# Last layer of a four-layer network: attention and expert loop in one block, keys and values projected first, first attentions' maxima 15 heads ahead

## The chip, the cores and the metric

The kernel runs on one core of one Trainium2 chip. Its time is the device time of one execution in microseconds (us), the median of the runs made. Engines are named as in the profile: PE (TensorE matmuls) and PEld (its weight loads), DVE (VectorE), ACT (ScalarE), POOL (GpSimd), SP (SyncE, which issues most transfers). Each engine works through its own instructions in order and waits on semaphores that others raise.

## The reference

Eight sequences of 256 tokens, width 128, and a context of 512 rows for each go through four layers; each adds an attention over the context and then a feed-forward part to `x`.

```python
x = x + L0_xattn(layernorm(x), ctx)    # 16 heads of depth 8, softmax over 512 keys
x = x + L0_ffn(layernorm(x))           # 16 experts of 64, top 4, and a shared one
x = x + L1_xattn(layernorm(x), ctx)    # x W1 + mean(ctx) W2 + b
x = x + L1_ffn(layernorm(x))           # 7 gated experts, top 1, and a shared one
x = x + L2_xattn(layernorm(x), ctx)    # 16 heads, causal: token t sees context rows 0..t
x = x + L2_ffn(layernorm(x))           # 8 gated experts, top 2
x = x + L3_xattn(layernorm(x), ctx)    # one head of depth 128, biases
# L3_ffn: 64 experts, each relu(x keys_e) values_e with keys, values 128 x 128
sel_val, sel_idx = top_k(sigmoid(x @ expert_sel.T), 4)
out = sum over the 4 chosen e of  sel_val_e * relu(x @ keys_e) @ values_e
return x + out
```

## The kernel before

`x` stays on the chip as 16 tiles of 128 tokens, two to an example. Each phase is a `Block`: one instruction stream for each engine, and all engines meet at its end before any begins the next.

**The attentions with 16 heads** (`attention_phase`, layer 0 and, with `causal`, layer 2). Softmax maxima need the logits first with queries on partitions: PE makes them (`logits_qk`, L863 or L858), DVE takes the maximum (`maximum`, L668 or L663). The maxima of a group g of 8 heads are split into bf16 parts by POOL (`split_max`, L495 to L504), transposed by PE (`turn_max`, L927), copied by ACT (`keep_max`, L755) and written by two transfers into three extra rows of the stacked queries (`aug_in`, L411). With them PE makes the logits anew with keys on partitions (`logits_kq`, L885 or L879), ACT takes exponentials (L728 or L726), in layer 2 POOL cuts the diagonal (L525), and PE multiplies by the values (`weigh_v`, L903). Loop `i` runs over 8 examples, `h` over 16 head steps; in step (i, h) PE does `logits_kq` of head h and `logits_qk` of the head that `logits_slot` names. That head is 16 - LAG = 13 heads further on, and before the loop 13 heads of maxima are made alone. In one step of each turn stand also: projection of keys at h = 1 and queries at h = 2 of example i + 2, `turn_max(i, 1)` at h = 4 (needed at h = 8), values at h = 5, `turn_o(i - 1)` at h = 9, `project_o` at 10, `add_to_x` (DVE) at 11, and `turn_max(i + 1, 0)` at h = 12 (needed at h = 16), which first waits for `x_done`, the end of `add_to_x`. All of these use one bank, `misc`. SP issues in a fixed order: `aug_in(i, 1)`, context, the parts of keys and queries of i + 2 to DRAM (`parts_out`), their return stacked (`stack_in(i + 2, 0)`, L405), `aug_in(i + 1, 0)`, `stack_in(i + 2, 1)`.

**Layer 3** is two blocks. `layer3_attention` loops over the examples b. PE's order in a turn: `turn(b)` (probabilities transposed, L1775), `turn_x(b+1)` (L1760, waits for DVE's `pre_scale`), `project(b+1)` with keys (L1746), values (L1750) and queries (L1753), `weigh(b)` (L1783), a routing transpose (L1546), `find_logits(b+1)` (L1768), routing ranks (L1604), `project_out(b)` (L1789), routing logits (L1560). DVE's: copies of the transposed probabilities (L1945), scaling, bias, `keep_v(b+1)` (L1881, waits for the values), `dve_pick(b-2)` (L1574 to L1592), `maxima(b+1)` (L1887), `dve_place(b-2)` (ends in L1619, the row positions), `combine(b+2)` (L1897, adds layer 2's expert rows), `add_to_x(b)`, statistics, `pre_scale(b+2)`. POOL issues indirect transfers: `gather(b+2)`, four of L1978, fetches layer 2's rows, and `pool_scatter(b-2)`, eight of L1629, writes normalised rows into the experts' regions in DRAM. After the turns DVE makes the tables (`dve_table`, `dve_packed`, to L1687). Then the block ends, and `experts_phase` opens one whose 32 steps load four tiles of rows from SP (L2312) and POOL (L2347), transpose (L2384), multiply by keys (L2405) and values (L2415) and store (L2316). SP and POOL begin it with a wait for `scattered`, that is for the last scattered row to have landed. Then POOL gathers 64 times (L2137) and DVE adds each into `x` (L2148). `end_phase` is a block of its own: one transfer of all of `x` (1024 KB, L2514).

Of the kernel before, what the change touches and what calls it, by code (L numbers as in the profile page):

```python
# [29 lines left out]
ds = bass.ds  # L30

P = 128
B = 8
# [51 lines left out]
class Core:  # L85


    def __init__(self, nc, ctx):
        self.nc, self.ctx = nc, ctx
# [162 lines left out]
def attention_phase(c, layer, arg):  # L252
# [9 lines left out]
    with Phase(c, tag) as ph:  # L262
# [16 lines left out]
        attn = sb("attn", [P, TPB, P], F32)  # L279
# [64 lines left out]
        def stacked(stack_of, src, p, g, par):  # L344

            slots_of = src[p, :, 64 * par:64 * par + 64, :].rearrange("s (d j) k -> s d j k", d=D)[:, :, 4 * g:4 * g + 4, :]
            return stack_of[64 * par:64 * par + QROWS, p, 4 * g:4 * g + 4, :], slots_of
# [9 lines left out]
        LAG = 3  # L357
# [8 lines left out]
        with nc.Block() as block:  # L366
# [97 lines left out]
            def _(pool):  # L464
# [98 lines left out]
                for i in range(B):  # L563
# [3 lines left out]
                    for h in range(1, H + 1):  # L567
# [4 lines left out]
                        if h == LAG - 1:  # L572
                            split_max(chain, i, 1)
# [5 lines left out]
                        if h == LAG + 7 and i + 1 < B:  # L579
                            split_max(chain, i + 1, 0)  # L580

            @block.vector
            def _(dve):
# [86 lines left out]
                def normalise(b, g):  # L670
# [7 lines left out]
                    reach(dve, turned_o, b)  # L678
                    nc.vector.tensor_tensor(attn[:, :, :].rearrange("q t (h d) -> q t h d", h=H)[:, :, 4 * g:4 * g + 4, :], sums[:, :, :, 0:D],
# [21 lines left out]
                for i in range(B):  # L701
                    for h in range(1, H + 1):
# [8 lines left out]
                        if h == 11 and i > 0:  # L711
                            add_to_x(i - 1)
# [5 lines left out]
            def _(act):  # L718
# [89 lines left out]
                for i in range(B):  # L808
                    for h in range(1, H + 1):
# [10 lines left out]
                        if h == LAG + 1:  # L820
                            keep_max(i, 1)
                        if h == 5 and i + 1 < B:
                            keep_v(i + 1)
                        if h == 9 and i > 0:
                            keep_o(i - 1)
                        if h == LAG + 9 and i + 1 < B:
                            keep_max(i + 1, 0)
# [5 lines left out]
            def _(pe):  # L833
# [97 lines left out]
                def turn_o(b):  # L931
                    reach(pe, norm_done, GROUPS * (b + 1))
                    for t in range(TPB):
                        last = nc.tensor.transpose(misc[:, P * t:P * t + P], attn[:, t, :], c.ident[:, :])
# [20 lines left out]
                def program(masked):  # L955
# [3 lines left out]
                    for h in range(H - LAG):  # L959
# [7 lines left out]
                        if h == 8:  # L967
# [9 lines left out]
                    for i in range(B):  # L977
                        for h in range(1, H + 1):
# [19 lines left out]
                            if h == LAG + 1:  # L998
# [6 lines left out]
                            if h == 9 and i > 0:  # L1005
# [5 lines left out]
                            if h == LAG + 9 and i + 1 < B:  # L1011
# [437 lines left out]
class Routes3:  # L1449


    def __init__(self, c, ph, arg):
# [41 lines left out]
        self.counted, self.table_done, self.table_in = sem("r_counted"), sem("r_table_done"), sem("r_table_in")  # L1494
        self.turn_bank, self.logit_bank, self.rank_bank, self.count_bank = c.bank[1], c.bank[0], c.bank[2], c.bank[4]
# [140 lines left out]
    def dve_table(self, dve):  # L1636
# [33 lines left out]
        v.tensor_copy(self.owner[:, 0:quarters], self.owner_row[:, 0:quarters])  # L1670
        v.tensor_copy(self.first_pair[:, :], self.first_mix[:, :])
# [18 lines left out]
def layer3_attention(c, arg, routes):  # L1690
# [3 lines left out]
    with Phase(c, "a3_") as ph:  # L1694
# [29 lines left out]
        with nc.Block() as block:  # L1724
            @block.sync
            def _(sp):
# [10 lines left out]
                routes.rows_from_columns(sp)  # L1737

            @block.tensor
            def _(pe):  # L1740
                def project(b):
# [9 lines left out]
                    last.then_inc(proj_v, 1)  # L1751
                    pe.wait_ge(pre_kept, b + 1)
# [42 lines left out]
                project(0)  # L1795
                find_logits(0)
                for b in range(B):
                    turn(b)
                    if b < B - 1:
                        turn_x(b + 1)  # L1800
                        project(b + 1)
                    weigh(b)
                    if b >= 1:
                        pe.wait_ge(full_q, min(b + 2, B))
                        routes.pe_turn(pe, b - 1)
                    if b < B - 1:
                        find_logits(b + 1)
# [3 lines left out]
                    project_out(b)  # L1811
# [7 lines left out]
                routes.pe_count(pe)  # L1819

# [769 lines left out]
```

## Time and profile before

| | us |
|---|---|
| median of 3 runs (lowest, highest) | 1374.17 (1372.29, 1382.35) |
| the profiled execution | 1377.46 |
| its span in the trace | 1375.8 |
| mean granted PE clock | 0.779 of 2.4 GHz |

The page gives the busy time of each engine, the span in 40 slices, the transfer queues, the chain of work that ended last, and the costliest groups of instructions. A busy share is an average over very different stages, so the rows that count here are those of single stretches. A granted clock of 1.00 is 2.4 GHz and 0.50 is 1.2 GHz; a value between is a mix in time.

### The profile page before, as it was taken

To read this page: it belongs to the slowest core of one execution; us is meant where nothing else is said; L and a number is where in the kernel's file an instruction comes from. 1 tells how busy PE (TensorE), PEld (TensorE's weight loads), DVE (VectorE), ACT (ScalarE), POOL (GpSimd) and SP (SyncE) were. 2 spreads that over 40 slices of the span, in tenths; PEclk is the share of its full clock that TensorE was granted. 3 is DMA by queue.
4 is the path that set the end of the run, shared out by engine and by line. 5 is a ranking of instruction groups with operands and counts; after the bars stand their busy time and mean duration, and the time that the engine had idled before them with its cause. 6 is when DMAs were issued, how large, how long until landed. Compare 5 with 4: busy or idle time off the path is not lost. (4 is left out here: it accounts for less than half of the span.)

```text
span 1375.8 us, 22317 instructions
## 1 busy us (share of the span) xinstructions
PE 936.7 (68%) x6791; PEld 599.5 (44%) x6791; DVE 699.0 (51%) x2387; ACT 466.1 (34%) x977; POOL 478.7 (35%) x754
## 2 busy tenths in 40 slices
PE   3799998769978279954778973079967664199200
PEld 2233333244656159842333322079954443198100
DVE  5688888353233324345566534024436878466222
ACT  2378887641221112212455442012214443044000
POOL 2433340016510130042545431700022476543475
PEclk8599999968975589985677565589988876599655
DMA  6254562379999728513344310168841111277212
GB/s 207 66 174 150 170 198 90 108 305 419 419 379 408 303 93 234 160 45 96 128 138 145 122 63 11 51 199 239 234 141 45 46 58 40 62 210 209 71 53 68
DMA packets 122954, 218.63 MB, mean 159 GB/s; under 512 B 14714, under 2 KB 87180, under 8 KB 112980
## 3 DMA queue, kind: packets, MB, share of 16 engines
q1 hardware_dynamic: 111556, 196.71, 42.4%
q0 software_dynamic: 9216, 18.89, 4.7%
q10 hardware_dynamic: 2064, 1.57, 0.4%
q8 instruction: 60, 0.98, 0.3%
q14 instruction: 58, 0.48, 0.1%
HBM read 100.33 MB, written 116.39 MB: 158 GB/s over the span
## 5 line engine op out<-in xcount | busy, mean ns | idle before, releaser
L668 DVE TENSOR_REDUCE a_neg_max<-bank 128x1 f32<-128x512 f32 x256 | 163.0, 684 | 45.2 <-PE bank L863 43.2
L728 ACT ACTIVATE wb<-bank 128x512 f32<-128x512 f32 x256 | 145.2, 599 | 47.0 <-PE bank L885 46.5
L663 DVE CUSTOM_DVE_ANT_0 bank<-bank,a_tri 128x128 f32<-128x128 f32 (+1 forms) x256 | 84.4, 389 | 61.2 <-PE bank L858 60.5
L2384 PE MATMUL bank<-ident,e_xs 128*128 128x128 f32 x192 | 39.1, 287 | 98.0 <-DMA e_xs<-rows_in 61.3
L863 PE MATMUL bank<-a_KS,a_QS 48*128 48x512 bf16 x256 | 99.0, 420 | 9.4 <-issue 8.6
L885 PE MATMUL bank<-a_QS,a_KS 51*128 51x256 bf16 x512 | 93.9, 280 | 14.1 <-DMA a_QS<-a_m_rows 6.7
L2459 DVE TENSOR_TENSOR e_hT<-e_silu,bank 128x512 f32<-128x512 f32 x64 | 44.0, 688 | 97.7 <-ACT e_silu L2435 83.7
L2435 ACT ACTIVATE e_silu<-bank 128x512 f32<-128x512 f32 x64 | 38.2, 597 | 160.4 <-PE bank L2398 160.4
L903 PE MATMUL bank<-wb,a_V 128*9 128x256 f32 x1024 | 80.2, 387 | 7.5 <-ACT wb L728 5.8
L1978 POOL DMA_INDIRECT a_back<-rows_out,pos x32 | 31.5, 984 | 146.2 <-POOLq L2303 127.1
L1629 POOL DMA_INDIRECT rows<-xn,r_pos x64 | 64.4, 1006 | 51.2 <-DVE r_pos L1619 32.9
L525 POOL TENSOR_SCALAR_AFFINE_SELECT a_E<-a_E 128x256 f32<-128x256 f32 x128 | 51.6, 407 | 82.0 <-ACT a_E L726 81.5
L726 ACT ACTIVATE a_E<-bank 128x384 f32<-128x384 f32 x128 | 61.5, 494 | 48.2 <-PE bank L879 46.3
L1130 PE MATMUL bank<-xnT,wa 128*128 128x512 f32 x112 | 64.2, 681 | 16.1 <-PEq L2158 15.0
L2137 POOL DMA_INDIRECT e_back<-rows_out,r_pos_out x64 | 60.5, 945 | 36.6 <-issue 19.2
L2453 DVE COPY e_xT<-bank 128x128 f32<-128x128 f32 (+1 forms) x96 | 39.8, 415 | 64.1 <-PE bank L2384 64.1
L2398 PE MATMUL bank<-e_xT,e_up_w 128*128 128x128 f32 x512 | 70.3, 282 | 0.0
L885 PEld LDWEIGHTS bank<-a_QS,a_KS 51*128 51x128 bf16 x512 | 28.8, 95 | 94.9 <-ACT wb L728 64.6
L2401 PE MATMUL bank<-e_xT,e_up_w 128*128 128x128 f32 x512 | 69.3, 280 | 0.0
L2384 PEld LDWEIGHTS bank<-ident,e_xs 128*128 128x128 f32 x192 | 25.4, 149 | 99.6 <-issue 99.0
L879 PE MATMUL bank<-a_QS,a_KS 51*128 51x256 bf16 (+1 forms) x256 | 50.6, 312 | 21.8 <-DMA a_QS<-a_m_rows 19.8
L2398 PEld LDWEIGHTS bank<-e_xT,e_up_w 128*128 128x128 f32 x512 | 64.9, 199 | 0.0
(351 smaller groups left out, 2121.4 us busy)
## 6 DMA issues: line engine op xcount, KB each, us to landing
rows<-wb SPq DMA_DIRECT2D x17, 4096.0 KB, 29.9
e_up_w<-in_f_w SPq DMA_DIRECT2D x64, 512.0 KB, 3.9
rows_in<-wa SPq DMA_DIRECT2D x8, 1024.0 KB, 9.4
wa<-in_f_w SPq DMA_DIRECT2D x8, 1024.0 KB, 7.4
rows_out<-e_y SPq DMA_DIRECT2D x32, 256.0 KB, 2.7
a_KS<-a_k_dram SPq DMA_DIRECT2D x32, 192.0 KB
wa<-in_f_w SPq DMA_DIRECT2D x8, 768.0 KB, 7.2
wb<-in_f_w SPq DMA_DIRECT2D x8, 768.0 KB, 25.3
```

Of the source, the lines that this page charges most:

```text
L663: nc.vector.tensor_tensor_reduce(out=a_bank[n % 3][:, near], in0=a_bank[n % 3][:, near], in1=tri[:, :, :].rearrange("q n k -> q (n k)")[:, ...
L668: nc.vector.tensor_reduce(least, a_bank[(2 * n + t) % 3][:, :], AX.X, ALU.max, negate=True).then_inc(max_done, 1)
L726: nc.scalar.activation(E[:, h % EBUFS, :], b_bank[h % 2][:, 0:SPAN], ACT.Exp).then_inc(exp_done, 1)
L728: nc.scalar.activation(E[:, h % EBUFS, 512 * u:512 * u + 512], b_bank[u][:, :], ACT.Exp).then_inc(exp_done, 1)
L863: last = nc.tensor.matmul(out, QS[rows, p, j, P * t:P * t + P], KS[rows, p, j, :], start=True, stop=True)
L885: last = nc.tensor.matmul(out, KS[rows, p, j, P * t:P * t + P], QS[rows, p, j, :], start=True, stop=True)
L903: last = nc.tensor.matmul(o_bank[G % 2][32 * m:32 * m + PVC, first:TOK], V[:, b % 2, k, h, :], E[:, h % EBUFS, at:at + TOK - first], start ...
L1130: nc.tensor.matmul(up_bank[n % 2][:, :], up[i], rhs, start=True, stop=True).then_inc(up_done, 1)
L1629: pool.indirect_dma_start(out=c.rows3[:, :], out_offset=bass.IndirectOffsetOnAxis(ap=self.pos[:, K * t + j:K * t + j + 1], axis=0), in_=c. ...
L2384: return nc.tensor.transpose(x_bank[:, P * j:P * j + P], xs[:, k % 4, P * j:P * j + P], c.ident[:, :])
L2398: last = nc.tensor.matmul(c.bank[k % 2][:, P * j:P * j + P], up_w[:, k % 3, P * j:P * j + P], xT[:, k % 2, :], start=True, stop=True)
L2401: last = nc.tensor.matmul(c.bank[2 + k % 2][:, P * j:P * j + P], up_w[:, k % 3, HID + P * j:HID + P * j + P], xT[:, k % 2, :], start=True, ...
```

## The change

1. **One block in layer 3.** `experts_phase` builds its five loops as functions, and `layer3_attention` calls each at the end of that engine's stream. Each begins with a wait for a new semaphore `table_known`, raised by DVE once the tables that the loops read are there (ahead of `dve_packed`). The loop's buffers, which had their own place, now lie in `c.wb`, where layer 2's expert weights were.
2. **The output leaves by example.** `end_phase` is gone; after its loop SP waits for each example's 8 combined rows and stores it (8 transfers of 128 KB).
3. **PE's and ACT's order in layer 3's attention**: keys and values first, queries later.
4. **`LAG` from 3 to 1** in both attentions with 16 heads: maxima 15 heads ahead. `turn_max(i + 1, 0)` goes from h = 12 to 11 and loses its wait for `x_done` (now at h = 1 of the next turn); `turn_o`, `project_o`, `add_to_x` go from 9, 10, 11 to 12, 13, 14; `attn` gets two buffers.
5. `stacked` names the same bytes with one dimension less.

```diff
-        LAG = 3
+        LAG = 1
...
-                    reach(dve, turned_o, b)
+                    reach(dve, turned_o, b - 1)
...
-                        if h == 8:
+                        if h == 9:
...
                             turn_max(0, 0)
...
+                            if h == 1:
+                                reach(pe, x_done, i - 1)
...
-                            if h == 9 and i > 0:
-                                reach(pe, full_v, min(i + 2, B))
-                                reach(pe, rows_m, 2 * i + 2)
+                            if h == 11 and i + 1 < B:
+                                reach(pe, full_v, i + 2)
+                                turn_max(i + 1, 0)
+                            if h == 12 and i > 0:
+                                reach(pe, rows_m, min(2 * i + 3, 2 * B))
                                 turn_o(i - 1)
-                            if h == 10 and i > 0:
+                            if h == 13 and i > 0:
                                 project_o(i - 1)
-                            if h == LAG + 9 and i + 1 < B:
-                                reach(pe, full_v, i + 2)
-                                reach(pe, x_done, i)
-                                turn_max(i + 1, 0)
...
                 for b in range(B):
                     turn(b)
                     if b < B - 1:
-                        turn_x(b + 1)
                         project(b + 1)
                     weigh(b)
+                    if b < B - 1:
+                        turn_x(b + 1)
+                    project_out(b)
+                    if b < B - 1:
+                        project_q(b + 1)
+                        find_logits(b + 1)
                     if b >= 1:
                         pe.wait_ge(full_q, min(b + 2, B))
                         routes.pe_turn(pe, b - 1)
-                    if b < B - 1:
-                        find_logits(b + 1)
                     if b >= 2:
                         pe.wait_ge(full_v, min(b + 2, B))
                         routes.pe_rank(pe, b - 2)
-                    project_out(b)
...
                 routes.pe_count(pe)
+                loop_pe(pe)
...
                     act.wait_ge(head_out, b + 1)
                     need(act, out_done, b)
                     nc.scalar.copy(headT[:, :], o_bank[:, 0:TOK]).then_inc(head_kept, 1)
+                    if b < B - 1:
+                        pre_keep(b + 1)
+                        project_q(b + 1)
...
+        def store_x(sp):
+
+            xs_out = c.out.rearrange("b (t p) d -> p (b t) d", p=P)
+            for b in range(B):
+                sp.wait_ge(back_used, K * TPB * (b + 1))
+                tiles = slice(TPB * b, TPB * b + TPB)
+                sp.dma_start(xs_out[:, tiles, :], c.x[:, TPB + TPB * b:TPB + TPB * b + TPB, :]).then_inc(c.x_stored, 16)
+            sp.wait_ge(c.x_stored, 16 * B)
```

## Rows read from the trace of the kernel before

**Rows 1.** Busy time by stretch (engines, PE clock, DMA share, GB/s): the stages.
```profile
54.00:270.00 216.00, 199.28 (x1980) 71.39 (x1980) 161.84 (x313) 167.34 (x341) 60.86 (x150) 0.96 0.45 142
651.60:818.00 166.40, 136.94 (x1166) 54.66 (x1166) 93.73 (x541) 84.29 (x212) 84.95 (x224) 0.66 0.38 123
1019.60:1185.70 166.10, 87.33 (x369) 61.01 (x369) 122.26 (x421) 57.50 (x115) 95.86 (x96) 0.75 0.18 53
1194.40:1281.50 87.10, 79.69 (x640) 74.16 (x640) 51.62 (x128) 34.88 (x96) 34.30 (x64) 0.95 0.69 192
1281.50:1366.30 84.80, 0.00 (x0) 0.00 (x0) 22.62 (x65) 0.00 (x0) 60.51 (x64) 0.50 0.20 53
```

**Rows 2.** Timeline (start, us, engine, line; idle before): the tail.
```profile
1365.92 0.35 DVE L2148 SCALAR_TENSOR_TENSOR x<-e_back,r_gate,x 128x128 f32<-128x128 f32 x1 [0.88 <-DMA e_back<-rows_out,r_pos_out]
1370.37 0.38 SPq L2514 DMA_DIRECT2D out<-x  x1
```

**Rows 3.** Transfer issues, whole span: count, KB, median us to landing.
```profile
rows_out<-e_y SPq DMA_DIRECT2D x32, 256.0 KB, 2.7
rows_out<-e_y SPq DMA_DIRECT2D x64, 64.0 KB, 3.4
e_back<-rows_out,r_pos_out POOLq DMA_INDIRECT x64, 2.5
```

**Rows 4.** Timeline: from the last scatter and table to the loop.
```profile
1184.70 0.96 POOL L1629 DMA_INDIRECT rows<-xn,r_pos  x1 [0.30 <-issue]
1185.06 0.17 DVE L1687 CAST r_pos_out<-r_shift_f 128x16 int32<-128x16 f32 x1
1194.44 9.32 SPq L2312 DMA_DIRECT2D e_xs<-rows  x12
1198.27 1.09 PE L2384 MATMUL bank<-ident,e_xs 128*128 128x128 f32 x4 [34.46 <-DMA e_xs<-rows]
```

**Rows 5.** Timeline of PE, then DVE: layer 3's attention.
```profile
1040.70 0.64 PE L1760 MATMUL bank<-ident,xn 128*128 128x128 f32 x2
1099.17 0.69 PE L1760 MATMUL bank<-ident,xn 128*128 128x128 f32 x2 [5.67 <-DVE xn L1914]
1099.65 1.91 PE L1746 MATMUL bank<-a_ctxT,a_w 128*128 128x512 f32 x2
1101.36 1.91 PE L1750 MATMUL bank<-a_w,a_ctxT 128*128 128x128 f32 x8
1103.07 1.06 PE L1753 MATMUL bank<-xnT,a_w 128*128 128x256 f32 x2
1119.35 1.89 PE L1783 MATMUL bank<-a_probT,a_v 128*128 128x256 f32 x8
1145.46 3.59 PE L1783 MATMUL bank<-a_probT,a_v 128*128 128x256 f32 x8 [3.06 <-DVE a_probT L1945]
...
1103.31 0.69 DVE L1881 TENSOR_TENSOR a_v<-bank,a_bias_vo 128x512 f32<-128x512 f32 x1 [1.89 <-PE bank L1750]
1107.40 1.48 DVE L1887 TENSOR_REDUCE a_neg_max<-bank 128x1 f32<-128x512 f32 x2 [0.34 <-PE bank L1768]
```

**Rows 6.** Timeline of POOL: first scatter, and its longest later wait.
```profile
1078.57 1.00 POOL L1629 DMA_INDIRECT rows<-xn,r_pos  x1 [24.56 <-DVE r_pos L1619]
1142.92 0.95 POOL L1629 DMA_INDIRECT rows<-xn,r_pos  x1 [6.36 <-DVE r_pos L1619]
```

**Rows 7.** PE's groups in 651.6 to 818 us, layer 2's attention.
```profile
L879 PE MATMUL bank<-a_QS,a_KS 51*128 51x256 bf16 (+1 forms) x256 | 50.6, 312 | 21.8 <-DMA a_QS<-a_m_rows 19.8 <-ACT a_E L726 1.7
L858 PE MATMUL bank<-a_KS,a_QS 48*128 48x128 bf16 x230 | 44.9, 310 | 0.0
L927 PE MATMUL bank<-ident_bf,a_m_part 128*24 128x128 bf16 x30 | 5.0, 258 | 11.9 <-POOL a_m_part L504 4.6 <-issue 3.9 <-DVE x L693 2.3
```

**Rows 8.** Timeline of PE and SP: waits for the extra rows, layers 0 and 2.
```profile
53.99 0.39 PE L885 MATMUL bank<-a_QS,a_KS 51*128 51x256 bf16 x1 [5.35 <-DMA a_QS<-a_m_rows]
651.61 0.39 PE L879 MATMUL bank<-a_QS,a_KS 51*128 51x256 bf16 x1 [6.46 <-DMA a_QS<-a_m_rows]
672.61 0.39 PE L879 MATMUL bank<-a_QS,a_KS 51*128 51x256 bf16 x1 [4.75 <-DMA a_QS<-a_m_rows]
708.22 0.28 PE L879 MATMUL bank<-a_QS,a_KS 51*128 51x256 bf16 x1 [2.78 <-DMA a_QS<-a_m_rows]
...
669.46 1.57 SPq L411 DMA_DIRECT2D a_QS<-a_m_rows  x2
```

**Rows 9.** Busy time by stretch: turns of layer 2, from one turn_max(i+1, 0) to the next.
```profile
714.25:732.89 18.64, 13.83 (x154) 6.49 (x155) 12.89 (x76) 10.88 (x28) 11.57 (x31) 0.90 0.46 143
753.98:776.90 22.92, 21.42 (x154) 8.21 (x155) 12.88 (x76) 11.04 (x28) 11.73 (x31) 0.50 0.38 122
```

More of the change, by code:

```diff
@@ L710, in _ @@
                             maximum(i + 1, H - LAG)
[L711 removed]
+                        if h == 14 and i > 0:
                             add_to_x(i - 1)
@@ new lines, in table_known, with loop_sp, load, store @@
+        def table_known(eng):
+            if routes is not None:
+                eng.wait_ge(routes.table_known, 1)
+        def loop_sp(sp):
+            table_known(sp)
+            def load(s, k):
+                need(sp, turned_x, s + k - 3)
+                if routes is None:
+                    sp.dma_start(columns(xs, k), rows_of(c.rows_in, s + k)).then_inc(x_in[k % 4], 16)
+                else:
+                    for tile, rows in two_tiles(sp, s + k, 0):
+                        sp.dma_start(tile, rows).then_inc(x_in[k % 4], 16)
+            def store(s, k):
+                sp.wait_ge(y_ready, s + k + 1)
+                sp.dma_start(rows_of(rows_out, s + k), columns(y, k)).then_inc(stored[k % 4], 16)
+            def load_up(k):
+                need(sp, up_done, k - 2)
+                sp.dma_start(up_w[:, k % 3, :], arg[f"f{layer}_w"][:, ds(entry(sp, k), 2 * HID)]).then_inc(up_w_in[k % 3], 16)
+            def slot(s, k):
+                if alive(s, k, 3):
+                    load(s, k + 3)
+                if m.gated and alive(s, k, 2):
+                    load_up(k + 2)
+                if alive(s, k, -2):
+                    store(s, k - 2)
+            if m.gated:
+                load_up(0)
+                load_up(1)
+            sp.wait_ge(c.scattered, 16 * (m.before + NT * K))
+            for k in range(3):
+                load(0, k)
+            in_slots(T, slot)
+            if layer == 3:
+                store_x(sp)
+            if layer == 2:
+                for k in range(4):
+                    sp.wait_ge(stored[k], 16 * T // 4)
@@ L2335, in _, with loop_pool, load, slot @@
+        def loop_pool(pool):
+            table_known(pool)
+            def load(s, k):
+                need(pool, turned_x, s + k - 3)
+                for tile, rows in two_tiles(pool, s + k, 2):
+                    pool.dma_start(tile, rows).then_inc(x_in_pool[k % 4], 16)
+            def slot(s, k):
+                if alive(s, k, 3):
+                    load(s, k + 3)
+            if routes is not None:
+                pool.wait_ge(c.scattered, 16 * (m.before + NT * K))
                 for k in range(3):
@@ new lines, in loop_act, with slot @@
+        def loop_act(act):
+            table_known(act)
+            def slot(s, k):
+                if not m.gated and alive(s, k, 1):
+                    copy_up(act, nc.scalar.copy, k + 1, 0, up_w_act)
+                if not alive(s, k):
+                    return
+                if m.gated:
+                    act.wait_ge(silu_go, k + 1)
+                    need(act, hT_ready, k - 1)
+                    nc.scalar.activation(silu[:, k % 2, :], c.bank[k % 2][:, :], ACT.Silu).then_inc(silu_done, 1)
+                else:
+                    act.wait_ge(up_done, k + 1)
+                    need(act, down_done, k - 1)
+                    nc.scalar.activation(hT[:, k % 2, :], c.bank[k % 2][:, :], ACT.Relu).then_inc(hT_ready, 1)
+            if not m.gated:
+                act.wait_ge(weights_in, 16 * 8)
+                copy_up(act, nc.scalar.copy, 0, 0, up_w_act)
+            in_slots(T, slot)
@@ L2484, in experts_phase @@
+        if routes is None:
+            with nc.Block() as block:
+                block.sync(loop_sp)
+                block.gpsimd(loop_pool)
+                block.tensor(loop_pe)
+                block.scalar(loop_act)
+                block.vector(loop_dve)
+        else:
+            layer3_attention(c, arg, routes, loop_sp, loop_pool, loop_pe, loop_act, loop_dve)
         if layer == 1:
@@ L2525, in build @@
             phase(c, arg)
-        end_phase(c, out)
         release_used(c)
```

306 lines of the change are left out of this document (123 added, 183 removed).

## Prediction

> **What bounds the kernel now.** I read the busy time by stretch first [rows 1]. It shows five stages with different limits. Layer 0's attention (216 us) keeps PE busy for 199 us at a clock of 0.96: PE is the bound. Layer 2's attention (166 us) has PE busy for 137 us but at a mean clock of 0.66. In layer 3's attention (166 us) DVE is busy for 122 us and POOL for 96 us. POOL's pauses of 0.3 us between issues are not in that: from its first scatter at 1078.57 to 1136.56, 44 issues in 58 us, it had one pause over 0.6 us. So POOL and DVE bound it together. The expert loop (87 us) is PE's, the gather (85 us) POOL's. Then come the timelines at the two block ends. At the end of attention the last scatter ends at 1185.66 and the last table at 1185.23, yet the first load of the loop is issued at 1194.44 [rows 4]: 8.8 us in which nothing is busy. At the end the last sum is made at 1366.27, the output is issued at 1370.37 and the span ends at 1375.8 [rows 2]: 9.5 us. The groups and waits of PE in layer 2 name what PE stands for besides its own work: 19.8 us for the extra rows and 11.9 us ahead of `turn_max` [rows 7].
>
> **Part 1, one block.** The 8.8 us hold a meeting of five engines. What stays is that the loads need the last scattered row in DRAM. No row shows when a scatter lands; the nearest are a gather of the same size, 2.5 us after its issue, and stores of 64 KB, 3.4 us [rows 3]. I take 2.8 from the issue at 1184.70, so 1187.5, and 0.5 for SP to read its table entry, as the chain of waits has it just ahead of the first load. The load goes at 1188.0, not 1194.44: 6.4 us saved, of which I take 6.3, as `table_known` and one more chained wait cost about 0.1. Bounds: 4.1 if only the meeting goes that the tail also shows (1366.27 to 1370.37) [rows 2], 7.0 with a landing at 2.5 and a hidden table read. The first matmul of the loop follows its load by 3.8 us as now [rows 4]; DVE is free at 1185.2, before that. The loop's steps do not change. The new buffer places cost nothing in any row: no weights of layer 2 are read any more.
> The Trainium skill (DMA: Bandwidth & Descriptors, "Anatomy of one DMA — SWDGE (gpsimd) path") gives about 2.0 us of fixed cost to such a transfer, most of it the receipt for the write. By that, with 0.96 us of issue before it, the row would be there at 1187.7, and the part would be worth 6.1 rather than 6.3; the trace has no scatter landing to hold against it.
>
> **Part 2, output by example.** Seven stores lie under the gather, where DMA is 0.20 busy [rows 1]. The last one, 128 KB, can go at 1366.4; the nearest landings are 2.7 and 3.4 us [rows 3]. I take 2.6, as it has half the bytes of the first, and 0.2 for the end: 1369.2 in place of 1375.8, 6.6 us saved (bounds 6.0 and 7.0).
>
> **Part 3, layer 3's order.** Now PE stands 5.67 us until DVE has scaled the next x, and only then makes keys, values and queries, so DVE waits 1.89 for the values and 0.34 for the logits [rows 5]. After the change keys and values run in that pause. What is late next is the chain behind `weigh(b)`: two ACT copies (0.37 each), queries, ACT's 0.47, logits. At full clock I count 1.75 for `weigh`, 0.5 to the head's copy, 0.4 to the copy of x, 0.5 queries, 0.6 ACT, 1.0 to the first logits: 4.8 us after the probabilities. DVE's own work until the maxima is 5.2 us, so DVE no longer waits and a turn saves 2.2. But keys and values now end about 5 us before the probabilities are there, and PE pauses right ahead of `weigh`. The rows show what that does: after 3.06 us of waiting `weigh` took 3.59, not 1.89 [rows 5]. Then the chain takes about 6.4 where 7.1 is now, and the turn saves 0.7. The first turn even loses: there `turn_x` ran at once at 1040.70 [rows 5] and DVE had its logits at 1047.2; now `weigh` stands behind keys and values until 1043.5 and the logits come 1.5 later. Turns b = 1 and 2 save about 1.1 and 1.6. So POOL's first scatter [rows 6] comes 1.2 earlier.
> From there POOL binds: 12 issues a turn at about 1.28 us are 15.4 us against a turn of 16.7, and DVE's `combine` then waits for the gathers. By that count the gather of example 7 ends 1.3 us earlier, measured from the first scatter, and the scatter that now waits 6.36 us [rows 6] goes 2.0 to 3.5 earlier; the 32 scatters from there run without a pause. Taken: 1.2 and 2.8, together 4.0. Bounds: 0, where every turn is at half clock and the first loses more, and 7, where every turn saves 2.2 at DVE and POOL's pause takes it all.
> The Trainium skill (TensorE: Matmul & The Clock Gate, "HAM oscillation — how this bites in real kernels") says that a pause of PE in each turn of a loop brings the clock down in each turn. By that all seven turns here would be the cold kind, and the part would be worth 1.5 or so instead of 4.0.
>
> **Part 4, maxima 15 heads ahead.** At the start PE waits 5.35 us (layer 0) and 6.46 us (layer 2) for the extra rows [rows 8]; SP issues them only after the returns of example 1, so they do not come sooner. Two more heads of maxima fit in: 2 x 2 x 0.69 = 2.7 us of DVE in layer 0, 2.1 us in layer 2. The loop has two heads less to do. Where PE is the bound that is 4 matmuls of 0.42 in layer 0: 1.5 us saved (bounds 0 and 3), and 1.2 in layer 2 (4 of 0.31).
> In layer 2's turns `turn_max` waits go: POOL's split no longer stands behind DVE at h = 2, and the one of h = 11 has lost `x_done` and lies three steps behind its maxima. They are 4.6 + 3.9 + 2.3 = 10.8 us (the other 1.1 are ACT's and stay) [rows 7]. Of that 3.3 come back in turns 0, 1 and 3, where SP issues the extra rows late because the returns of i + 2 stand ahead of them: at 669.46, after ACT had them at 666.2, which gave the wait of 4.75 [rows 8]. Of the waits at h = 16 two (1.16 and 1.08) are not SP's and go. The waits at h = 8, like that of 2.78 [rows 8], stay: `turn_max(i, 1)` stays at h = 4. Sum 1.2 + 7.5 + 2.2 = 10.9. DVE is busy 12.9 of 18.6 us in a fast turn [rows 9], so part of it turns into waits for DVE and ACT; I take 3 off: 8. Bounds: 2 (all but the start and little else comes back) and 11.
> `turn_o`, `project_o` and `add_to_x` only move; their results are needed three steps later, and the wait for `x_done` at h = 1 has three heads of work before it (0.98 a time if that cover is gone). The earlier wait for the stacked keys, h = 1 and 9, finds rows issued a turn before. Layer 0 has next to none of these waits (1.3 us).
> **Part 5.** Over one stretch of these transfers nearly every packet in the transfer view already has 2048 bytes, a whole row of the new form: nothing taken; an issue at 0.70 against 0.34 for a plain load bounds it.
>
> **The sum.** 6.3 + 6.6 + 4.0 + 1.5 + 8.0 = 26.4. The profiled execution took 1377.46 (span 1375.8 and 1.7 around it), so it would take 1351. It lay 3.3 above the median of the runs; against the median it is 1347.8, and I forecast 1348.
>
> **The clock of layer 2, not in the sum.** Turns cost 18.6 us at a clock of 0.90 and 22.9 at 0.50 [rows 9], with the same instructions. The drops at 672, 708 and 729 each follow a wait for extra rows. Over the stage about four of eight turns are slow. I take the mix as it is, for the two longest waits stay.
>
> **The rivals.**
> *Layer 2 stays at 2.4 GHz* (0.10). For: most short waits go. Against: those of 4.75 and 2.78 stay. Four slow turns become fast, 4 x 4.3 = 17 more: 1331.
> *Nothing from the maxima* (0.15): the extra rows are SP's to deliver, and what `turn_max` gives up is waited for at h = 8 and 16. For: SP's place in turn 0. Only parts 1 to 3 count, 16.9: 1357.
> *The meeting was cover* (0.08): the scatters need those 8 us to land, or the loop's code has to come in first, so the junction gives 0. For: the gap there is 8.8, at the tail 4.1. Against: gathers land in 2.5. 1354.
> *Not faster: the clock is lost* (0.07). One mechanism: PE's pauses now end right before its work, in layer 3 ahead of `weigh`, in layer 2 at the waits for extra rows that a faster PE reaches sooner, so the four fast turns go to half clock, +17, and layer 3's turns give back their 4 and 0.9 a turn, +6 for seven. Total -26.4 + 17 + 4 + 6: 1375, and from there slower; from three lost turns on it is no longer 1% faster.
> The forecast itself has 0.60. Its own range is 1339 to 1357: the bounds above, taken together.
> **The numbers.** 1% is about what a measurement of this kernel can tell from no change: 1360.4 and 1387.9. Faster by over 1%: 0.57 of the forecast's 0.60, 0.10, 0.13 of 0.15, 0.07 of 0.08: 0.87, less 0.02 for what I have not seen, 0.85. Same: 0.13, slower: 0.02. The range that leaves out 2 in 10 is 1334 to 1361, from most of the first rival to the third with a slower clock.
>
> **What would show each step.** Right: the first load of the loop within 3.5 us of the end of the last scatter, the span's end within 3.2 us of the last L2148; DVE's wait before L1881 gone, POOL's wait of 6.4 down to about 3; L927 with under 2 us of waits in layer 2, the first wait for extra rows down to 2.6 in layer 0 and 4.4 in layer 2. Wrong: a mean clock in layer 2's stage other than 0.60 to 0.72, the waits of L879 grown by what L927 lost, `weigh` at 3.6 in every turn, or the loop's steps over 2.4 us each with the new buffers.

## The result and the profile after

The changed kernel takes 1366.78 us, median of 8 runs (1361.49 to 1370.87); the kernel before, run beside it, takes 1373.96 (8 runs). The ratio is 0.9935, with a 95% interval of 0.9909 to 0.9960. The forecast was 1348 and its range 1334 to 1361, so the time lies outside it; the way was right, the size was not: by the ratio about 9 us came of 26 (the two medians differ by 7.2). Run once more later (below, `after_again`), the ratio was 0.9934 (0.9910 to 0.9958).

The profiled execution of the changed kernel has a span of 1363.5 us, 12.3 less than that of before. That is more than the medians differ by, because the profiled execution of before was slow in a stretch that the change does not touch: from layer 0's last `project_o` to layer 2's first logits it took 363.1 us, and in the 13 other profiles of this study 357.5 to 362.2. So the gain is read stage by stage, and how far one profile of a stage can be trusted is read from its spread over the profiles. The table has the time between two marks in each profile: layer 0's attention from its first logits with keys on partitions to its last `project_o`; layer 2's from its first logits of all to its last `project_o`; layer 3's from its first `turn_x` to the start of its last scatter; the junction from there to PE's first matmul of the loop; the tail from the start of the last sum to the end. Times are in us; "SP old" means that in that layer SP issues rows and returns as before.

| profile | layer 0 | layer 2 | layer 3 | junction | tail |
|---|---|---|---|---|---|
| before (LAG 3) | 218.3 | 187.7 | 154.8 | 13.6 | 9.9 |
| the changed kernel (LAG 1), twice | 218.5, 218.0 | 186.5, 190.6 | 158.1, 157.9 | 7.1, 7.2 | 3.9, 3.9 |
| LAG 3, SP old, all profiles (count) | 214.9 to 219.7, mean 217.8 (5) | 187.7 to 190.6, mean 189.4 (4) | | | |
| LAG 1, SP old, all profiles (count) | 215.3 to 221.7, mean 218.7 (8) | 183.4 to 190.6, mean 186.8 (6) | | | |

In the stretches of the changed kernel, PE in layer 3 is busy for 94.5 us (87.3 in [rows 1]) with the same 369 matmuls, so more of them ran at 1.2 GHz; layer 2's clock is 0.65 (0.66 before). The columns are those of [rows 1].

```profile
54.00:272.70 218.70, 199.71 (x1981) 71.92 (x1981) 159.78 (x311) 168.58 (x342) 60.97 (x150) 0.97 0.45 140
648.50:818.90 170.40, 141.33 (x1184) 55.84 (x1184) 94.01 (x537) 84.62 (x214) 84.86 (x224) 0.65 0.38 120
1027.10:1185.30 158.20, 94.52 (x369) 62.59 (x369) 117.17 (x401) 56.19 (x116) 86.04 (x88) 0.77 0.15 47
```

The timeline at the two block ends, against [rows 4] and [rows 2]:

```profile
1185.27 1.23 POOL L1632 DMA_INDIRECT rows<-xn,r_pos  x1 [0.31 <-issue]
1187.16 0.17 DVE L1691 CAST r_pos_out<-r_shift_f 128x16 int32<-128x16 f32 x1
1188.50 9.18 SPq L2344 DMA_DIRECT2D wb<-rows  x12
1192.41 1.09 PE L2418 MATMUL bank<-ident,wb 128*128 128x128 f32 x4 [26.76 <-DMA wb<-rows]
...
1359.59 0.35 DVE L2167 SCALAR_TENSOR_TENSOR x<-wb,r_gate,x 128x128 f32<-128x128 f32 x1 [1.39 <-DMA wb<-rows_out,r_pos_out]
1359.97 0.37 SPq L2182 DMA_DIRECT2D out<-x  x1
```

From the last scatter to the first load it is 3.23 us, 9.74 before: 6.5 less. The last store is issued 0.38 us after the last sum's start, and the span ends 3.5 us later at 1363.5. Both parts came as forecast. What is missing is in the attentions.

In layer 2 the waits of PE in the loop's turns (the waits view from 656 to 800 us, and to 803 before) are these. For `turn_max` (L929, L927 before) they fell from 9.3 us, besides 1.1 for ACT, to 4.9 (and 0.4 for ACT); but those for the extra rows, 13.3 us before in the same turns, are 14.2:

```profile
PE bank L881 <- DMA a_QS<-a_m_rows: 14.2, 7, 3.2
PE bank L929 <- POOL a_m_part L506: 4.9, 7, 0.9
```

The end of one turn of it in the timelines of PE, then ACT, then SP:

```profile
683.47 0.37 PE L929 MATMUL bank<-ident_bf,a_m_part 128*24 128x128 bf16 x2 [0.30 <-POOL a_m_part L506]
...
692.23 0.28 PE L881 MATMUL bank<-a_QS,a_KS 51*128 51x256 bf16 x1 [2.69 <-DMA a_QS<-a_m_rows]
...
683.88 0.36 ACT L757 COPY a_m_rows<-bank 24x256 bf16<-24x256 bf16 x1
...
681.31 2.73 SPq L385 DMA_DIRECT2D a_q_dram<-a_q_part  x3
686.09 0.82 SPq L407 DMA_DIRECT2D a_KS<-a_k_dram  x1
...
688.49 0.70 SPq L407 DMA_DIRECT2D a_QS<-a_q_dram  x1
689.23 1.57 SPq L413 DMA_DIRECT2D a_QS<-a_m_rows  x2
```

ACT has the rows at 684.24. SP still waits until 686.09 for the query parts of the next example but one to land in DRAM (the last landed at 686.03), then issues the first four returns, and issues the rows at 689.23, five microseconds late.

In layer 3 the timelines of PE, DVE and POOL:

```profile
1083.32 1.99 PE L1790 MATMUL bank<-a_probT,a_v 128*128 128x256 f32 x8 [1.01 <-DVE a_probT L1962]
...
1095.65 1.05 PE L1755 MATMUL bank<-a_w,a_ctxT 128*128 128x128 f32 x8
1099.64 3.78 PE L1790 MATMUL bank<-a_probT,a_v 128*128 128x256 f32 x8 [2.94 <-DVE a_probT L1962]
...
1103.88 1.23 PE L1796 MATMUL bank<-a_w,a_headT 128*128 128x128 f32 x4
...
1088.72 1.48 DVE L1904 TENSOR_REDUCE a_neg_max<-bank 128x1 f32<-128x512 f32 x2 [0.73 <-PE bank L1775]
...
1107.75 1.48 DVE L1904 TENSOR_REDUCE a_neg_max<-bank 128x1 f32<-128x512 f32 x2 [3.39 <-PE bank L1775]
...
1078.25 1.00 POOL L1632 DMA_INDIRECT rows<-xn,r_pos  x1 [25.02 <-DVE r_pos L1622]
...
1143.91 0.96 POOL L1632 DMA_INDIRECT rows<-xn,r_pos  x1 [6.86 <-DVE r_pos L1622]
```

From the second turn on DVE no longer waits for the values (1.89 us in [rows 5]). It waits for the logits instead, 0.73 us where `weigh` ran at 2.4 GHz (granted clock 1.00) and 3.39 us where it ran at 1.2 GHz (0.50) after a pause of 2.94. The wait of POOL is 6.86, as it was 6.36 [rows 6].

### The profile page after: what moved, and what is told of

The parts are those of the page before. It is cut to its first block and busy times, and to the rows that moved or that the text cites. A ratio compares the mean times of both kernels' runs of the same rounds, so it can differ in the third digit from the quotient of the medians.

```text
span 1363.5 us, 22303 instructions
## 1 busy us (share of the span) xinstructions
PE 944.2 (69%) x6791; PEld 601.0 (44%) x6791; DVE 700.6 (51%) x2387; ACT 464.9 (34%) x977; POOL 477.8 (35%) x754
## 5 line engine op out<-in xcount | busy, mean ns | idle before, releaser
L2156 POOL DMA_INDIRECT wb<-rows_out,r_pos_out x64 | 60.5, 945 | 36.0 <-issue 18.9
L881 PE MATMUL bank<-a_QS,a_KS 51*128 51x256 bf16 (+1 forms) x256 | 51.4, 312 | 22.7 <-DMA a_QS<-a_m_rows 20.2
L2432 PEld LDWEIGHTS bank<-e_xT,e_up_w 128*128 128x128 f32 x512 | 65.5, 200 | 0.0
L2435 PEld LDWEIGHTS bank<-e_xT,e_up_w 128*128 128x128 f32 x512 | 64.2, 197 | 0.0
L2418 PE MATMUL bank<-ident,e_xs 128*128 128x128 f32 x64 | 18.4, 288 | 61.9 <-DMA e_xs<-rows_in 60.9
L1232 POOL TENSOR_TENSOR wb<-f_prod,f_relu 128x512 f32<-128x512 f32 x32 | 39.9, 1268 | 47.1 <-DVE f_prod L1213 46.6
```

Source lines behind the costliest of these rows:

```text
L2156: pool.indirect_dma_start(out=back[:, n % BACK, :], out_offset=None, in_=rows_out[:, :], in_offset=bass.IndirectOffsetOnAxis(ap=pos[:, n:n ...
L2432: last = nc.tensor.matmul(c.bank[k % 2][:, P * j:P * j + P], up_w[:, k % 3, P * j:P * j + P], xT[:, k % 2, :], start=True, stop=True)
L2435: last = nc.tensor.matmul(c.bank[2 + k % 2][:, P * j:P * j + P], up_w[:, k % 3, HID + P * j:HID + P * j + P], xT[:, k % 2, :], start=True, ...
```

## The experiments

All are edits of the changed kernel unless said otherwise. Ratios are to the kernel before, run on the same chip. Two ratios whose intervals overlap are not told apart by them.

**The changed kernel again.** No edit.

> The changed kernel once more, unaltered, on the same chip as the next three, to compare them with it. As before: 1366.8 us, 0.9935 of the kernel before; layer 0's turns 26.95 us, layer 2's first turn 22.6, layer 3 from its first `turn_x` to the last scatter 158.1 us.

1365.5 us, ratio 0.9934 (0.9910 to 0.9958); layer 0's turns 26.95 us in three of four, layer 2's first turn 23.0, layer 3 157.9. It repeats, and layer 2 alone moves by 4 us between executions.

**Layer 3's old order.**
```diff
-                    project(b+1); weigh(b); turn_x(b+1); project_out(b); project_q(b+1); find_logits(b+1)
+                    turn_x(b+1); project(b+1); project_q(b+1); weigh(b); ...; find_logits(b+1); ...; project_out(b)
```

> The changed kernel with layer 3's PE and ACT order as before; all else stays changed. Theory C (the clock): with keys and values ahead, PE stands idle 2.7 to 2.9 us right before `weigh` in the turns in which `combine` waited for a gather, and `weigh` then takes 3.1 to 3.8 us, so DVE waits 3.39 and 2.25 us for the logits; the old order gives the last scatter back 3.3 us: 1363.5 us in all, `weigh` at 1.9 to 2.3 in the turns before the last, DVE waits under 0.4 us for the logits from the fourth turn on. Rival D: the order brought its 4 us and something else in the stage (the merged block, the buffers) took 7: then the old order makes it slower, 1371. Rival E: POOL alone bounds the stage, the order is worth nothing: 1366.8.

1362.4 us, ratio 0.9883 (0.9836 to 0.9930), and layer 3 took 155.0 us in place of 158.1. In all six other profiles of this study that have the new order unaltered it took 156.8 to 158.3. So the order costs 3.1 us of this stage; by it rivals D and E fall.

**Both old attentions.** `attention_phase` as before (LAG 3).

> The changed kernel with both attentions with 16 heads as before (LAG 3, the old positions, the wait for `x_done` at h = 12, one buffer for `attn`); layer 3 stays changed. Theory S (SP's order): in the changed kernel `turn_max` waits 5.7 us less in layer 2, but PE then waits at h = 8 and 16 for extra rows that SP issues behind the returns of example i + 2; the maxima are worth 1 to 2 us in all: 1368, with layer 2's stage 1 us longer and layer 0's 0.3 shorter. Rival F (my forecast's terms): 9.5 us: 1376. Rival G: the new positions cost time in layer 2 through the clock: 1364.

1363.0 us, ratio 0.9892 (0.9853 to 0.9932). The totals don't separate it from the changed kernel, whose interval (0.9909 to 0.9960) overlaps with this one. The median lies nearest to rival G (1364), which wants layer 2 shorter with LAG 3; its profile has 188.8 us there and 219.7 in layer 0, against 186.5 and 190.6, 218.5 and 218.0 of the changed kernel, so rival G is not borne out. By the means of the table LAG 1 is worth 2.6 us in layer 2 and costs 0.9 in layer 0, but the ranges behind these means overlap: neither number is clear of what one kernel moves by itself.

**Block and output only.** Both edits together.

> Only the merged block, its buffers and the output by example; layer 3's order and both attentions as before. Junction 6.5 and tail 6.0 us less, as the two traces show: 1374.0 - 12.4 = 1361.6 us, faster than the changed kernel by 5. If the parts worked together (the order or the maxima pay only in the merged kernel), it is no faster than the changed one, 1367 or more.

1362.0 us, ratio 0.9889 (0.9846 to 0.9933): the two parts that came as forecast give at least all of the gain.

**Extra rows ahead of the returns on SP.**
```diff
                         parts_out(i + 2)
-                        stack_in(i + 2, 0)
                     if i + 1 < B:
                         aug_in(i + 1, 0)
                     if i + 2 < B:
+                        stack_in(i + 2, 0)
                         stack_in(i + 2, 1)
```

> The changed kernel with SP's order turned round: the extra rows of i + 1 (`aug_in(i + 1, 0)`) are issued ahead of the returns of i + 2 (`stack_in(i + 2, 0)`). Theory S: the waits at h = 16 (3.21, 2.69, 2.44, 1.26 us, 9.6 in all) are SP's; in turn 1 the rows are ready at 684.2 and issued at 689.2, so they come 5 us sooner and those waits go; the returns come 1.6 us later and PE waits for them at h = 1 (about 3 us in turn 0, about 1 in others): 4 us less, 1362.5. Rival H: the chain of latencies from `turn_max` over ACT's copy and the transfer is what is waited for; SP's order changes nothing: 1366.8. Rival K: the returns become the new wait in each turn and take all back: 1367, with waits for `a_KS` at h = 1 that equal those removed.

1389.5 us, ratio 1.0102 (1.0060 to 1.0143): slower by 1%, beyond rival K. PE's waits in layer 0 and, below, in layer 2:
```profile
PE bank L887 <- DMA a_QS<-a_q_dram: 12.5, 6, 3.6
...
PE bank L881 <- DMA a_QS<-a_q_dram: 15.5, 6, 5.0
```
Layer 0 took 236.8 us, 18 more: its turns 0 to 4 grew from 27.0 to 27.4 us to between 28.3 and 32.1. SP now stands waiting for the rows, which in layer 0 are ready late, and the returned queries, needed with LAG 1 already at h = 1, come too late. With LAG 1 neither of the two orders on SP serves both.

**ACT issues the extra rows of layer 2.**
```diff
 (keep_max, after its copy, where causal and g == 0)
+                        reach(act, rows_m, 2 * b + g + 1)
+                        for par in range(2):
+                            nc.scalar.dma_start(QS[...], m_rows[...]).then_inc(aug[p][g], 16)
```

> The changed kernel with the extra rows of heads 0 to 7 in layer 2 issued by ACT right after its copy, not by SP behind the returns of example i + 2. Theory S (SP's place is what PE waits for): the first six turns of layer 2, which take 20.2 to 23.1 us with either LAG, lose their waits at h = 16 (3.2, 2.7, 2.4, 1.3 us) and the returns stay in time: 8 to 10 us less, 1358; each issue takes ACT about 0.55 us, 1.1 a turn, which it has (it is busy 83 of 168 us). Rival H: the waits stay, as the rows' own chain (turn, copy, issue, landing) is as long: no change, 1367. Rival N: ACT's issues hold up its exponentials, and PE waits for these instead: 1367 or more.

1364.5 us, ratio 0.9902 (0.9868 to 0.9936), layer 2 189.0 us: no gain that can be told. The waits between 660 and 760 us:
```profile
PE bank L888 <- DMA a_QS<-a_q_dram: 4.9, 3, 2.2
PE bank L888 <- DMA a_QS<-a_m_rows: 0.9, 1, 0.9
```
The rows' waits went (14.2 us in the same window of the changed kernel, 0.9 now), as theory S has it, and the returned queries took part of their place, which none of the three expectations had. With LAG 1 they are needed two steps sooner than with LAG 3.

**No returns in layer 2.**
```diff
-                    if i + 2 < B:
+                    if i + 2 < B and not causal:
                         parts_out(i + 2)
                         stack_in(i + 2, 0)
```
(and the same for `stack_in(i + 2, 1)` and the waits for them). This kernel leaves out work that the result needs, so its time shows only what that work costs.

> The changed kernel, which in layer 2 leaves out the writing and the return of the stacked keys and queries of examples 2 to 7 (12 parts and 8 returns of SP in each of six turns; the logits of these examples are made from old rows). Theory S: these are what holds up the extra rows; without them the waits at h = 16 go, and the turns 0 to 5 fall from 20.8 to 23.5 us to about 18.6, the length of a turn at 2.4 GHz, as no wait brings the clock down: 15 us less, 1352, mean clock in the stage over 0.8 (0.65 now). Rival O: the clock stays at 0.5 to 0.75 without them, since `turn_max` and the rows of heads 8 to 15 still wait: 5 us less or nothing, 1362 to 1367.

1348.5 us, ratio 0.9816 (0.9782 to 0.9851), 17 us under the unaltered kernel in the same comparison; layer 2 took 170.1 us. The length of each turn, from one `turn_max(i, 1)` to the next:

| layer 2, turn | 0 | 1 | 2 | 3 | 4 | 5 | 6 |
|---|---|---|---|---|---|---|---|
| before | 22.6 | 23.0 | 20.5 | 20.9 | 21.1 | 21.3 | 17.8 |
| changed | 22.6 | 22.2 | 20.8 | 21.6 | 23.4 | 20.7 | 15.9 |
| no returns | 19.7 | 22.3 | 20.1 | 20.2 | 17.6 | 16.0 | 14.6 |
| keys first, LAG 3, rows by ACT (below) | 21.5 | 20.5 | 20.4 | 20.6 | 20.6 | 19.2 | 21.3 |

Turn 0 took 22.2 to 23.0 us in all ten profiles in which SP issues rows and returns as before, whatever LAG and whatever the clock. These are the windows of that turn, before and changed:
```profile
656.67:679.26 22.59, 15.91 (x147) 6.38 (x147) 11.84 (x72) 10.43 (x27) 11.62 (x31) 0.73 0.40 126
```
```profile
653.52:676.13 22.61, 18.84 (x147) 6.76 (x147) 12.14 (x71) 10.39 (x27) 11.67 (x31) 0.51 0.40 124
```
PE was idle for 6.7 us at a clock of 0.73 in one and for 3.8 us at 0.51 in the other, and the turn took the same time, so neither PE's waits nor its clock set it. Without the returns it was 3 us shorter at a clock of 0.50:
```profile
658.60:678.25 19.65, 18.88 (x147) 6.65 (x147) 12.05 (x71) 10.33 (x27) 11.70 (x31) 0.50 0.28 103
```
So the parts and returns set turn 0, and turns 4 and 5 (5.8 and 4.8 us shorter than in the changed kernel) likewise. For turns 1 to 3 this is not shown: without returns they took 22.3, 20.1 and 20.2 us at clocks of 0.56, 0.74 and 0.70, within 1.4 us of the changed kernel, and the mean clock from 650 to 800 us was 0.70 (0.66 in the changed kernel), not the 0.8 of theory S. There rival O has its part. The DMA share of the same stretch fell from 0.41 to 0.22 as well, so SP's time and the traffic are not told apart.

**A fill for the pause ahead of `weigh`.**
```diff
+                    for _ in range(2 if b in (2, 5, 7) else 1):
                         for t in range(KT):
                             last = nc.tensor.matmul(v_bank[...], ctxT[...], w[:, 2, :], start=True, stop=True)
```

> The changed kernel with the 8 matmuls of layer 3's values made twice for examples 2, 5 and 7 (the second time over the same result, so nothing else changes), that is in the three turns in which PE pauses 2.7 to 2.9 us right before `weigh`. Theory C (the clock): about 1.7 us of more work fills half the pause; `weigh` of examples 1, 4 and 6 takes about 1.9 us instead of 3.12, 3.78 and 3.56, and DVE's waits of 5.05, 3.39 and 2.25 us for the logits shrink by 1.2 to 2.5 each: the last scatter comes 2 to 3 us sooner after layer 3's start, though work was added, 1364. Rival L: the logits are late because the chain behind the probabilities is long at any clock, and the fill only adds: no gain, or 0.5 us a turn more.

1362.6 us, ratio 0.9895 (0.9862 to 0.9927); layer 3 took 152.7 us, 5.4 less with more work. Of that, 1.5 us arose in turn 0, in which nothing was filled: the keys there took 1.02 us and not 1.91, the chip having given 2.4 GHz a little sooner. The rest fits theory C in two turns of three: `weigh` of examples 1 and 6 took 1.99 (3.12 and 3.56 before the fill), but that of example 4 still 3.64, and that of example 3, with nothing filled and a pause of 2.67, now 3.66. So a pause brings the clock down, yet its length alone does not tell when:
```profile
1135.40 1.99 PE L1791 MATMUL bank<-a_probT,a_v 128*128 128x256 f32 x8 [3.43 <-DVE a_probT L1963]
```

**`add_to_x` one step later.** `if h == 14 and i > 0` becomes `h == 15` on DVE.

> The changed kernel with `add_to_x` one step later on DVE (h = 15 in place of 14), so that it stands behind `normalise` of h = 15 and not ahead of it. Theory A: layer 0's turns take 26.95 us in place of 26.57 because PE waits 0.37 to 0.47 us at h = 16 for `a_attn`, whose `normalise` stands behind `add_to_x` and its statistics (0.9 us): turns of 26.57 again, layer 0's attention 2 us shorter (216.5 of 218.5), the whole 1 to 2 us less, 1365. Rival M: the 0.38 us a turn come from PE's new positions of `turn_o` and `project_o`: turns stay at 26.95.

1365.9 us, ratio 0.9927 (0.9899 to 0.9954). The waits for `a_attn` went, but layer 0's turns 1 to 4 stayed at 26.95 (26.67 to 27.09): theory A falls. That is the time that rival M forecast, but no run puts `turn_o` and `project_o` back, so its cause is neither shown nor ruled out. What PE waited for was the extra rows, 3.0 us in three turns. The three turns of the changed kernel from 118 to 200 us:
```profile
PE bank L887 <- DMA a_QS<-a_m_rows: 2.7, 3, 1.4
PE bank L887 <- ACT wb L730: 1.6, 6, 0.4
PE bank L905 <- ACT wb L730: 0.7, 3, 0.2
```
With LAG 3 the same turns had 3.9 us of waits for ACT and none for rows: LAG 1 takes 1.6 us from the waits for ACT and adds 2.7 for rows (and, before this edit, 0.5 for `a_attn`). Why the rows come later there than with LAG 3 no run shows.

**The keys alone first.**
```diff
-                    turn(b); project(b+1) [keys, values]; weigh(b); turn_x(b+1); ...
+                    turn(b); keys(b+1); turn_x(b+1); values(b+1); project_q(b+1); weigh(b); ... as before
```

> The changed kernel with a third order in layer 3: the keys of b + 1 right after `turn(b)`, then `turn_x`, values, queries, `weigh(b)` and the rest as before the change (ACT keeps the keys before it copies x). PE's pause then stands ahead of `turn_x`, as before the change, and 1.7 us shorter. If the pause ahead of `weigh` is what costs (theory C), this keeps the good half of the change: DVE's wait for the values goes from 1.9 to under 0.5 us, the first scatter comes at 48.7 us from layer 3's start or sooner (51.1 now), the last scatter 2 to 4 us sooner than with the old order: 1360. If DVE's waits were not what bound the stage (rival E, POOL alone): like the old order, first scatter at 48.6, 1363.5.

1361.1 us, ratio 0.9890 (0.9860 to 0.9921); layer 3 took 150.6 us: 7.5 less than with the new order and 4.2 less than with the old one. From the third turn on DVE's waits for values and logits are both short (under 0.3 and 0.9 us). The 6 us of pause stand ahead of `turn_x`; the values (1.92 us) and the queries behind it pay for the cold clock, and the keys are made already (`weigh`, which comes later, still takes 1.89 to 3.27 us):
```profile
1096.67 0.69 PE L1770 MATMUL bank<-ident,xn 128*128 128x128 f32 x2 [6.06 <-DVE xn L1934]
...
1099.11 0.69 DVE L1901 TENSOR_TENSOR a_v<-bank,a_bias_vo 128x512 f32<-128x512 f32 x1 [0.17 <-PE bank L1758]
1103.61 1.48 DVE L1907 TENSOR_REDUCE a_neg_max<-bank 128x1 f32<-128x512 f32 x2 [0.80 <-PE bank L1778]
...
1138.23 0.96 POOL L1632 DMA_INDIRECT rows<-xn,r_pos  x1 [5.41 <-DVE r_pos L1622]
```
The totals do not show these 4.2 us: with LAG 1 the ratio is 0.9890 here and 0.9883 with the old order, with LAG 3 0.9890 (next run) and 0.9889. The reading rests on the stage, which took 150.6 us in this profile and the next, and 154.8 to 155.0 in all three with the old order.

**The same with LAG 3.**

> The merged block and the output by example, layer 3 with the keys alone first, and both attentions as before the change (LAG 3). Layer 3 costs 150.6 us from its first `turn_x` to the last scatter, 4.2 less than with the old order, so 1362.0 - 4.2 = 1358 us, faster than both kernels. If the maxima 15 heads ahead are worth the 3 us of layer 2 that the profiles so far show and cost 1 in layer 0, it is 2 us slower than the same with LAG 1 (1361.1 measured, so 1363).

1358.0 us, ratio 0.9890 (0.9856 to 0.9924); layer 3 150.6 again. Next to the last kernel, 1361.1, the two LAGs can't be told apart in the total.

**The same with ACT issuing the rows of layer 2.**

> The kernel of the run just named, with the extra rows of heads 0 to 7 in layer 2 issued by ACT. With LAG 3 the returned keys and queries are needed two steps later than with LAG 1, where PE waited for them (0.9 to 2.2 us a turn) once the rows came sooner. Theory S: neither is waited for any more at h = 16 and 3; turns 0 to 5 of layer 2 fall from 21 to 23 us to 19.5 to 21.5: 6 us less than without it, 1352. Rival O (the clock): PE is at 1.2 GHz for most of these turns whatever it waits for, its own work is then 21.4 of 22.9 us, and the turns stay at 21.5 to 22.6: 1358.

1354.6 us, ratio 0.9862 (0.9836 to 0.9888), the fastest that does all the work: 11 us under the changed kernel in the same comparison. It is 3.4 under the same without the edit, with overlapping intervals. Layer 2 took 183.9 us. With LAG 3 the returns are in time, and the turns 0 to 5 fall from 22.2, 23.5, 21.3, 21.4, 23.4 and 21.7 us to those of the table. The mean clock from 650 to 800 us is 0.73, against 0.66 in the changed kernel. Theory S holds for the returns; for the rows it does not, as PE still waits for them, 1.4 to 1.6 us at the end of turns 0 to 5, though ACT issues them at once (below, first 650 to 800 us, then the waits from 660 to 760 us). What is left there is the rows' own way, 3.2 to 3.6 us from the issue of their second half to PE's start:
```profile
650.00:800.00 150.00, 114.62 (x1088) 47.01 (x1087) 91.25 (x526) 77.04 (x196) 79.26 (x212) 0.73 0.41 129
...
PE bank L888 <- DMA a_QS<-a_m_rows: 9.5, 8, 1.6
```

## Why the prediction missed

**Junction: right.** 6.3 us forecast. The load comes 6.5 us sooner after the last scatter, the first matmul 6.4. The terms fit too: the last scatter landed 2.5 us after its issue began (2.2 to 3.3 over all scatters) for the 2.8 taken, and the load was issued 0.7 us later for the 0.5 taken.

**Output: right, a little large.** 6.6 forecast, 6.0 measured. The term mis-sized is the landing of the last 128 KB with the end behind it: 3.5 us from its issue, 2.8 taken. Of its two rows [rows 3] the prediction went by the shorter landing, 2.7 us for 256 KB, because 128 KB are fewer bytes; but the row of 64 KB, with fewer still, took 3.4.

**Layer 3's order: wrong.** 4.0 forecast, -3.1 measured. The step that failed is what a turn saves at DVE: 2.2 us at full clock and 0.7 in a cold turn (one in which `weigh` runs at 1.2 GHz). From one start of DVE's maxima to the next, the changed kernel's turns with a warm `weigh` save 0.5, 1.3 and 0.8 us, the cold ones lose 0.8, 2.1 and 1.2, and the first turn loses 1.8: 3.3 lost in all. The prediction put the chain behind the probabilities at 4.8 us at full clock and 6.4 cold; it is longer. From the start of `weigh` to DVE's maxima it is 5.3 to 5.4 us at 2.4 GHz (1083.32 to 1088.72) and 6.7, 8.1 and 7.0 in the cold turns (1099.64 to 1107.75 the longest). DVE has about 4.7 us of work for this time where 5.2 were counted, so a turn at full clock still shows 0.5 to 0.8 us of wait, and a cold one 2.3 or 3.4 (5.1 in the second turn, where DVE has less work). The first turn was mis-sized as well: from the first `turn_x` to the second maxima it took 19.2 us where it took 17.3, 2.0 lost for 1.5 taken.

So POOL's first scatter came 2.4 us later where 1.2 earlier was forecast, and the scatter behind POOL's long wait another 1.3 later. That the cause is the work right behind the pause is shown by three runs: the old order gives the 3.1 us back, the fill gives 5.4, the keys alone 7.5. The second half of the rival with 0.07 (layer 3's turns give back their 4 us and lose 6 more) had this mechanism, at 10 us against the forecast where 7.1 came.

The Trainium skill (TensorE: Matmul & The Clock Gate, "HAM oscillation — how this bites in real kernels") ties such drops to PE's recurring pauses. The prediction let that rule make the part smaller, 1.5, and not turn its sign; the trace agrees with the rule in `weigh` after 2.94 us (3.78 us) and not, in the kernel with the fill, in that of 1.99 us after 3.43.

**Maxima ahead: wrong.** 9.5 forecast for both layers; by the means of the table 1.7 came, which is not clear of the noise: changing LAG alone moved the ratio by 0.004, 0.000 and 0.001 in the three pairs of kernels that allow it, in favour of LAG 3 in the first and of LAG 1 in the last. The prediction took back 3.3 us of the waits that go, "in turns 0, 1 and 3, where SP issues the extra rows late". The step that failed is that the other 7.5 us of them, and 2.2 at h = 16, would shorten turns. In each of the turns 0 to 5 SP carries the parts and returns of another example, a chain that begins with the keys and queries at h = 1 and 2 and ends with the rows for h = 16.

In the profiles of the table turns 0 to 5 of layer 2 take 130.3 us together with LAG 3 (mean of 4) and 130.2 with LAG 1 (mean of 6). Turn 6, which has no returns, fell from 18.9 to 17.3 in the mean, though it took 21.9 in one profile of LAG 1. Idle time hides this, since PE idle at 2.4 GHz and PE busy at 1.2 GHz fill the same turn: in the seven turns the waits for `turn_max` fell by 4.4 us, those for rows rose by 0.9, PE was busy for 121.8 us in place of 119.9, and the sum stayed, 147.2 for 147.1. What holds turns 0, 4 and 5 is the parts and returns, as the run without them shows; for turns 1 to 3 the cause stays open. In layer 0, where 1.5 us were forecast at the start, turns grew from 26.57 to 26.95 us. The rival "Nothing from the maxima", 0.15, had the mechanism and should have had more.

**The sum.** With the sizes of the stage table: -6.4 - 6.0 + 3.1 - 2.6 + 0.9 = -11.0, against the 8.9 that the ratio gives (5.5 to 12.5). Of the 15.4 us missing to the forecast's 26.4, layer 3 has 7.1, the maxima 7.8 and the output 0.6.

**Of the signs named:** the first load came 2.0 us after the last scatter's end (under 3.5), DVE's wait before the values is gone after the first turn, the clock of layer 2 is 0.65. Missed: the end 3.9 us after the last sum (3.2), POOL's wait 6.9 (3), `turn_max` with 4.9 us in the turns (2), and the first waits for rows, 5.38 in layer 0 (2.6; 5.35 before) and 5.40 in layer 2 (4.4; 6.46 before).

What stays open: how the clock chooses its turns (the fill changed turns that it did not touch), what holds turns 1 to 3 of layer 2, and how much of the 17 us without returns is SP's time and how much the DMA traffic's. SP's order turned round for layer 2 alone, or with LAG 3, was not tried.

## What to carry to other kernels

Before a wait is priced as a gain, follow the loop's other chains through the same turn: a queue that carries transfers for a later iteration can set a floor, and a shorter wait ahead of it then only moves. Turns of equal length at different idle times and clocks are a sign of such a floor. Where work is moved into a pause, ask what then stands right behind the pause: the work that the other engines wait for should not be the one that pays for the cold clock. Two kernels that differ by a few microseconds in 1370 are told apart by the time between marks of one stage (here to 0.3 us in layer 3, though only to 4 us in layer 2), not by their totals.

## What the hardware showed that I had not expected

Work added to TensorE's pauses made the stage shorter (158.1 to 152.7 us with 24 more matmuls), though not each pause that was filled kept its clock. And the same transfer of extra rows lands after very different times: 1.4 us after its issue ended at 690.80, with PE waiting for it, and 3.4 us after its issue ended at 133.60 in layer 0, where PE waited 1.20 us for it until 137.0. Both stood right behind the returns of another example; what made the difference no run here shows.
